# A selective-scan and router layer on eight cores: the front end's phases tied to the steps, scratch uses ahead of the sums, half of the tile transposes in bf16

### What is the reference?

```python
xn = _layernorm(x, axis=-1)                       # (4, 2048, 4096)
# selective scan, d = channel, n = 16 states
xp = einsum('bld,rd->blr', xn, x_proj_w)           # 160 columns: 128 dt, 16 B, 16 C
dt = softplus(einsum('blr,dr->bld', xp[..., :128], dt_proj_w) + dt_proj_b)
dA = exp(dt[..., None] * A)
dBx = dt[..., None] * B[:, :, None, :] * xn[..., None]
h = dA_t * h + dBx_t                              # over 2048 times
y = einsum('bdn,bn->bd', h, C_t) + D * xn
# router
logits = xn @ router_weight.T + router_bias       # 64 experts, top 8 of the softmax
ffn = xn * w_sum + w_dense @ expert_bias
out = x + y + ffn
```

### Which lines change?

The distance between row tiles goes from 27 to 24 steps, a multiple of the 8 steps of a group, so that each phase always falls on the same pair j. The phases are now listed: transposes (`TRP`), their copies two steps later (`EVP`), the spills (`SPP`), the projection's halves (`PJP`), the normalization (`NMP`). In the TensorE program the uses of the bank `scr` except `dt` come ahead of the step's sums (`pe_s`); the projection stays behind them. `pe_ut` goes from j = 4 to 5, its copy from j = 6 to 7. The router's and mean's phases move some steps back. On VectorE `dve_fin` comes before both scans of its step instead of between them. Of the eight batches of transposes of a row tile the last four are made from bf16: `act_norm` writes those 2048 columns as bf16 into the same buffer, and transposes and copies use a bf16 identity and a bf16 view of the bank. This holds for the first block's front end as well.

```diff
-FS = 27
+FS = 24
+TRP = (14, 16, 19, 22, 24, 27, 30, 32)
+EVP = tuple(ph + 2 for ph in TRP)
+SPP = tuple(ph + 3 for ph in TRP)
+PJP = ((17, 18), (20, 21), (23, 23), (25, 26), (28, 29), (31, 31), (33, 34), (36, 37))
+NMP = (12, 14, 20, 25)
...
+    def x16_of(r, p):
+        return xt_of(r)[:, p * 1024 : p * 1024 + 512].bitcast(BF16)
+    def bank16(bank):
+        return bank[:, 0 : TB // 2].bitcast(BF16)
...
@@ pe_tr
-            ti = T.transpose(out[:, m * 128 : (m + 1) * 128],
-                             xt_of(r)[:, (4 * i + m) * 128 : (4 * i + m + 1) * 128], idf[:])
+            if i < 4:
+                ti = T.transpose(out[:, m * 128 : (m + 1) * 128],
+                                 xt_of(r)[:, (4 * i + m) * 128 : (4 * i + m + 1) * 128], idf[:])
+            else:
+                ti = T.transpose(bank16(out)[:, m * 128 : (m + 1) * 128],
+                                 x16_of(r, i // 2)[:, (4 * (i & 1) + m) * 128 : (4 * (i & 1) + m + 1) * 128],
+                                 idb[:])
...
@@ tensor_program
             if q + 1 < NQ:
                 pe_b(q + 1)
+            if j == 5 and g + 1 < NG:
+                pe_ut(g + 1)
+            for r, ph in slots(q):
+                if ph in TRP:
+                    pe_tr(r, TRP.index(ph))
+                if ph == 39:
+                    pe_xt2(r)
+                if ph == 44:
+                    pe_wt(r)
             if q >= LAG:
                 pe_s(q - LAG)
             if j == 1 and g + 1 < NG:
                 pe_dt(g + 1)
-            if j == 4 and g + 1 < NG:
-                pe_ut(g + 1)
             for r, ph in slots(q):
-                if 12 <= ph < 28 and ph % 2 == 0:
-                    pe_tr(r, ph // 2 - 6)
-                if 15 <= ph < 31:
-                    pe_pj(r, (ph - 15) // 2, (ph - 15) % 2)
-                if ph == 33:
-                    pe_xt2(r)
-                if ph == 39:
-                    pe_wt(r)
+                for i in range(8):
+                    for part in (0, 1):
+                        if ph == PJP[i][part]:
+                            pe_pj(r, i, part)
...
@@ act_norm
-        A.activation(x1, x1, AF.Identity, bias=mo(r, 6), scale=mo(r, 5)).then_inc(a_n, 1)
+        x2 = x1 if p < 2 else x16_of(r, p)
+        A.activation(x2, x1, AF.Identity, bias=mo(r, 6), scale=mo(r, 5)).then_inc(a_n, 1)
...
@@ scalar_program
-            if j == 6 and g + 1 < NG:
+            if j == 7 and g + 1 < NG:
                 act_ut(g + 1)
...
-                if ph == 9:
+                if ph == 10:
                     act_chain(r)
-                if ph in (10, 13, 16, 19):
-                    act_norm(r, (ph - 10) // 3)
-                if 14 <= ph < 30 and ph % 2 == 0:
-                    act_ev(r, ph // 2 - 7)
-                if ph == 32:
+                if ph in NMP:
+                    act_norm(r, NMP.index(ph))
+                if ph in EVP:
+                    act_ev(r, EVP.index(ph))
+                if ph == 36:
+                    act_mean(r)
+                if ph == 40:
                     act_xp(r)
-                if ph == 24:
-                    act_mean(r)
-                if ph == 35:
+                if ph == 41:
                     act_xt2(r)
+                if ph == 42:
                     act_sm(r)
-                if ph == 37:
+                if ph == 44:
                     act_w(r)
-                if ph == 41:
+                if ph == 46:
                     act_wt(r)
...
@@ vector_program
-            dve_scan(q, 0)
             if j == LAG and g >= 1:
                 dve_fin(g - 1)
+            dve_scan(q, 0)
             dve_scan(q, 1)
...
-                if ph == 33:
+                if ph == 39:
                     dve_mx(r)
-                if ph == 36:
+                if ph == 41:
                     dve_w(r)
```

More of the change, by code:

```diff
@@ L52, in scratch_order @@
                 r, ph = (k + 1) * NTT + c, s - c * FS
-                if 12 <= ph < 28 and ph % 2 == 0:
-                    add(("tr", r, ph // 2 - 6))
-                if ph == 33:
+                if ph in TRP:
+                    add(("tr", r, TRP.index(ph)))
+                if ph == 39:
                     add(("xt2", r))
-                if ph == 39:
+                if ph == 44:
                     add(("wt", r))
@@ L105, in build_program @@
     idi = sb("idi", [128, 128], I32)
+    idb = sb("idb", [128, 128], BF16)
     id64 = sb("id64", [128, 64])
@@ L352, in sync_program @@
             for r, ph in slots(q):
-                if 16 <= ph < 24 and ph % 2 == 0:
-                    sp_spill(r, ph // 2 - 8)
+                if ph in SPP[:4]:
+                    sp_spill(r, SPP.index(ph))
                 if r == NTT and ph == 9:
                     sp_x(r + 1)
-                if ph == 28 and r + 2 < NK * NTT:
+                if ph == 34 and r + 2 < NK * NTT:
                     sp_x(r + 2)
-                if ph == 37:
+                if ph == 43:
                     sp_bc(r)
-                if ph == 43:
+                if ph == 48:
                     sp_wr(r)
-                if ph == 44 and r % NTT == NTT - 1:
+                if ph == 49 and r % NTT == NTT - 1:
                     sp_ws(r // NTT)
@@ L566, in act_ev @@
             A.wait_ge(p_pj, n - 1)
-        ai = A.activation(half(xn16, i & 1), src[:], AF.Copy, bias=0.0, scale=1.0)
+        ai = A.activation(half(xn16, i & 1), src[:] if i < 4 else bank16(src), AF.Copy, bias=0.0, scale=1.0)
         if i < 4:
@@ L782, in dve_ev @@
             V.wait_ge(p_pj, n - 1)
-        vi = V.tensor_copy(half(xn16, i & 1), trb[i & 3])
+        vi = V.tensor_copy(half(xn16, i & 1), trb[i & 3] if i < 4 else bank16(trb[i & 3]))
         if i < 4:
@@ L820, in vector_program @@
         V.tensor_scalar(idf[:], idi[:], 0, None, Op.is_equal)
+        V.tensor_scalar(idb[:], idi[:], 0, None, Op.is_equal)
         V.tensor_scalar(id64[0:64, :], idi[0:64, 0:64], 0, None, Op.is_equal)
```

### What does the profiler show before the change?

The page is one execution under the profiler, slowest core; times in us unless marked ns, Lnnn a source line. Parts: engine busy times, 40 slices in busy tenths (PEclk is TensorE's granted clock), DMA queues, the critical chain, the costliest instruction groups (busy, mean ns, idle before and its releaser), DMA issues.

```text
span 1602.6 us, 50532 instructions; the slowest of 8 cores (1593.9 to 1602.6 us)
## 1 busy us (share of the span) xinstructions
PE 1383.3 (86%) x18576; PEld 952.6 (59%) x18576; DVE 1386.8 (87%) x1369; ACT 1079.1 (67%) x2362; POOL 1365.7 (85%) x651
## 2 busy tenths in 40 slices
PE   0668989898988999989998898989898899989987
PEld 0446656565665666666665565656566566666664
DVE  4449898989888898989887989898988899999997
ACT  2556767677777867676768676767777765555563
POOL 1008988889897989888898898888989899999998
PEclk9779999999999999999999999999999999999999
DMA  7655222222233222322235232232122311111110
GB/s 253 157 138 178 67 82 61 88 61 81 68 114 110 68 88 54 95 64 85 61 91 126 55 78 71 65 85 54 35 68 60 115 38 41 42 41 42 41 35 15
DMA packets 124036, 126.90 MB, mean 79 GB/s; under 512 B 75346, under 2 KB 108754, under 8 KB 121554
## 3 DMA queue, kind: packets, MB, share of 16 engines
q1 hardware_dynamic: 123794, 123.66, 28.6%
HBM read 89.80 MB, written 33.82 MB: 77 GB/s over the span
## 4 chain that ended last, share of the span: by engine, by line
PE 45%; issue 17%; DVE 13%; ACT 12%; POOL 8%; DMA 3%; SPq 1%; DVEq 0%; POOLq 0%; ACTq 0%
PE be L459 17%; PE acc L488 16%; DVE ring L808 9%; POOL ring L890 6%; ACT ring L682 5%; PE scr L390 4%; PE fpj L410 3%; ACT bd L643 2%; DVE bns L754 2%; DMA xt_sb<-x 2%; PE acc L480 1%; PE scr L439 1%; POOL us L877 1%; ACT xt_sb L554 1%; ACT uts L661 1%
## 5 line engine op out<-in xcount | busy, mean ns | idle before, releaser
L808 DVE TENSOR_TENSOR_SCAN ring<-ring,hst,be 128x512 f32<-128x512 f32 x1024 | 1241.1, 1263 | 138.9 <-PE be L459 62.1
L890 POOL TENSOR_TENSOR ring<-ring,crep 128x1024 f32<-128x1024 f32 x512 | 1205.0, 2392 | 127.5 <-DVE ring L808 119.8
L682 ACT ACTIVATE ring<-dts,a_neg 128x512 f32<-128x512 f32 x1024 | 674.3, 711 | 51.1 <-DVE ring L808 51.1
L459 PE MATMUL be<-bd,uts 64*128 64x128 f32 x8192 | 601.9, 287 | 49.0 <-DVE ring L808 46.4
L459 PEld LDWEIGHTS be<-bd,uts 64*128 64x128 f32 x8192 | 505.8, 189 | 191.4 <-issue 190.2
L488 PE MATMUL acc<-ring,idf 64*64 64x256 f32 x8192 | 562.5, 390 | 37.3 <-POOL ring L890 30.8
L488 PEld LDWEIGHTS acc<-ring,idf 64*64 64x64 f32 x8192 | 279.2, 133 | 165.9 <-issue 56.2
L410 PE MATMUL fpj<-wcat,xn 128*128 128x224 bf16 x512 | 92.2, 275 | 38.0 <-ACT stg L572 34.2
L567 ACT ACTIVATE xn<-scr 128x512 bf16<-128x512 f32 x96 | 57.2, 596 | 94.0 <-PE fpj L410 82.9
L877 POOL TENSOR_TENSOR us<-dts,xnt 128x512 f32<-128x512 f32 x64 | 83.2, 1300 | 33.9 <-ACT dts L655 30.7
L667 ACT ACTIVATE hst<-ring 128x2 f32<-128x2 f32 x384 | 75.2, 196 | 42.2 <-DVE ring L808 42.0
(11 more groups left out here) (79 smaller groups left out, 485.9 us busy)
## 6 DMA issues: line engine op xcount, KB each, us to landing
xt_sb<-x SPq DMA_DIRECT2D x14, 2048.0 KB, 9.7
xns<-stg SPq DMA_DIRECT2D x128, 128.0 KB, 2.4
xnt<-xns SPq DMA_DIRECT2D x64, 256.0 KB, 3.3
crep<-bcs SPq DMA_DIRECT2D x32, 512.0 KB, 4.6
xnp<-xns SPq DMA_DIRECT2D x128, 128.0 KB, 3.3
out<-f SPq DMA_DIRECT2D x128, 128.0 KB, 2.5
ring<-wcat SPq DMA_DIRECT2D x4, 896.0 KB, 16.5
bd<-x SPq DMA_DIRECT2D x1, 2048.0 KB, 30.2
```

What stands on the lines that cost most here:

```text
L459: mi = T.matmul(be[q & 1][:, h * 512 + c * 128 : h * 512 + (c + 1) * 128], half(uts, g & 1)[h * 64 : h * 64 + 64, c * 128 : (c + 1) * 128] ...
L682: A.activation(half(aE[q % 3], i), half(dts, g & 1), AF.Exp, bias=0.0, scale=a_neg[:, n : n + 1]).then_inc(a_ex, 1)
L808: V.tensor_tensor_scan(half(hE[q % 3], i), half(aE[q % 3], i), be[q & 1].rearrange("p (t n) -> p n t", n=2)[:, i, :], hst[:, n : n + 1], O ...
L890: G.tensor_tensor(hC[q % 5], hE[q % 3], crep[:, j * 1024 : (j + 1) * 1024], Op.mult).then_inc(g_c, 1)
```

### What were the times without the change?

| what | us |
|---|---|
| median of three runs (lowest, highest) | 1606.95 (1606.03, 1607.95) |
| the profiled execution's own time | 1604.14 |
| its span on the slowest core, core 0 | 1602.6 |
| spans of the eight cores | 1593.9 to 1602.6 |
| PE busy | 1383.3 (86%) |
| DVE (VectorE) busy | 1386.8 (87%) |
| POOL (GpSimd) busy | 1365.7 (85%) |
| ACT (ScalarE) busy | 1079.1 (67%) |
| chain that ended last, by engine | PE 45%, issue 17%, DVE 13%, ACT 12%, POOL 8%, DMA 3% |

### What happened to the run time?

Run time went down by 3.4%.

| | before | after |
|---|---|---|
| median of the runs, us | 1606.58 | 1551.50 |
| lowest and highest of four | 1606.03, 1607.95 | 1550.39, 1556.22 |
| ratio, 95% interval | | 0.9661 [0.9647, 0.9674] |
| profiled execution's own time | 1604.14 | 1550.39 |
| its slowest core's span | 1602.6 | 1548.9 (core 1) |

The kernel became 3.4% faster, 55 us. The lower end of the prediction's range lay 3.5 us above the measured time.

What follows compares the result with a forecast made beforehand. GpSimd's load was taken as the floor, leaving at most some 85 us in the first three blocks. Removed waits 30 us and bf16 10, less 10 for the addition, net 30: 1577 us, range 1555 to 1603.

Steps and rivals of the forecast that it cites:

- the removed waits: First three blocks: most ScalarE waits for the projection (82.9 us) and transposes' for the bank (33.5) go; 30 us gained.
- the moved addition: VectorE, ahead of the scans: waits for the group's last sums, 0.45 us a group, 22 us over 48; counted as 10.
- TensorE's 11.6 us of waiting for it: TensorE: the sums' first matmuls would no longer wait 11.6 us for the final addition.
- bf16 gives 10 us: Tile transposes on TensorE: half in bf16 frees 20 of 62.1 us, of which perhaps 10 show.
- The floor, GpSimd's load: First three blocks, about 1120 us: GpSimd's load is about 1000 us, so at most some 85 us can be won.
- the last stretch's 97%: Last stretch, without front end: GpSimd busy 349.8 of 362 us; at that share the first three blocks need about 1035.

Runs made afterwards that it cites:

- the kernel with the collisions: Changed kernel with three of eight transpose batches per row tile one step earlier, right behind u's transposes, ScalarE's copies unmoved: 1573.9 us, ratio 0.9791.

### Why was the prediction wrong?

The forecast was faster, 1577 us, by 30 us; measured were 1551.5 us, 55 us faster. The direction and the place (waiting in the three blocks that have a front end beside them, none in the last block or in the start) were right, and the size was half. Two terms of the sum carry most of the miss of 25 us: the removed waits were taken at 30 us and gave 41, and the moved addition was charged 10 us and cost nothing that could be measured, perhaps giving 5. Point by point:

- **Main cause.** The new lists of phases, with their distance of 24 steps, are the main cause: with them alone on the kernel before, it took 1563.3 us, 41 of the 55 us. What they end is lateness of TensorE's spread. The input that ended last before a scan that had stood still was the spread for 97 of 110 us per core before, for 38 of 56 us with the phases alone, and for 19 of 35 us after the whole change (counted off in the traces, 120 to 1200 us). TensorE stopped some 49 us for the scratch bank before (120 to 1240 us) and not at all with the new phases. How much of the 41 us comes from these stops is not isolated. The nearest run puts three of a tile's eight transposes back into the step of u's transposes: TensorE stops 36 times, 36.8 us in all, and the kernel went from 1551.5 to 1573.9 us. These 22 us also hold the crowding of two sets of transposes into one step.
- **"ScalarE has room, so only a part reaches the scans: I take 30 us."** This step failed: a term of the sum that was too small, 30 us for 41, on a reading that was wrong. The prediction split the scans' idle time before into 59.8 us for TensorE's spread and 45.7 us for ScalarE, and put ScalarE's wait of 82.9 us for the projection first among the causes. Of the 45.7 us, the 33.2 us put down to ScalarE's saving of the states were waits for the spread as well, and only the decays' 12 us were ScalarE's. Its long waits were mostly slack: with the projection one step later ScalarE waited 97.6 us for it, and the kernel took 6 us more (1557.6 us). The waits for statistics and softmax, 51.6 us when put back, came with 9 us more (1560.3 us), but in that kernel too it was the spread that was later, by 18 us, behind 14.9 us of TensorE's waits for the bank. TensorE's stops, together with the crowding, cost 22 us. So "only a part" was right for ScalarE's waits and wrong for TensorE's, whose delays the scans felt. The single parts (22, 6 and 9 us) overlap, and don't add up to an account of the 41.
- **The addition ahead of the scans costs 10 us.** This step failed too. VectorE's final addition of a group does wait in its new place, 18.5 us in the three blocks or 0.39 us for each of 47, close to the 0.45 us that the prediction read from one group's timeline; and the last block, which the prediction left out, is 2 us longer (333.9 to about 336). But with the addition back between the scans TensorE's wait for it rose from 10.5 to 26.4 us and the scans' wait for TensorE from 18.3 to 36.1 us, and the kernel took 1556.3 us, not less than 1551.5, though the intervals overlap. The prediction charged the addition's wait with the other engines' times held still, and put TensorE's 11.6 us of waiting for it, which it named, at nothing in the sum.
- **bf16 gives 10 us.** With all transposes in fp32 the changed kernel took 1558.4 us, so 7 us. Near in size, by two errors that offset each other: the prediction took 20 us off TensorE, of which half would show, while 192 bf16 transposes kept TensorE busy 19.1 us and 192 in fp32 31.5 us, 12 us, of which more than half shows.
- **The uses of the bank ahead of the sums** had no price of their own in the forecast, and none was measured: with them put back behind the sums the kernel took 1550.5 us.
- **The floor, GpSimd's load**, held: it was busy 338.6 of 380 us before and 355.4 after, short of the last stretch's 97%. Part of what is left is the softmax's mask on VectorE: without it the changed kernel took 1543.3 us, 8 us less.
- **That the tiles are tied to the steps** is no gain by itself. With the distance of 24 steps instead of 27 and nothing else the kernel took 1623.2 us, 17 us more than before.

### What carries over to other kernels?

When engines run fixed programs in order, don't weigh a wait by its length but by whether it makes an input of the pacing engine late. Here 98 us of waiting on ScalarE, whose decays are ready some 4 us before their scan, came with 6 us more of the kernel's time, and 37 us of stops on TensorE, whose spread is ready 1.3 us before, with 22 us, crowding included. That the lead decides is the reading that fits; TensorE is also the fuller engine (355 of 380 us busy, ScalarE 295), and no run changed a lead by itself. Find the late input by counting off which of the needed instructions ended last: the named releaser put 33 of 110 us before, and 27 of 72 in the kernel with the collisions, on an instruction that the scan didn't need. A period that locks background work to the main loop makes every meeting of the two repeat, so choose the phases first and then lock; locked alone, the old phases cost 17 us, with TensorE behind u's copy for 50.6 us. And when an instruction is moved so that it waits, look at what its old place made others wait for before charging the wait.

### What did the runs show of the hardware?

VectorE's mask of 128x64 elements (a SCALAR_TENSOR_TENSOR with two inputs in SBUF) took 267 ns in the median before and up to 3.8 us after. The timeline of one, core 1 of the kernel after:

```profile
1153.94 6.97 POOL L915 TENSOR_TENSOR ring<-ring,crep 128x1024 f32<-128x1024 f32 x3
...
1157.13 0.14 DVE L799 RECIPROCAL smx<-mom 128x1 f32<-128x1 f32 x1
1157.19 3.81 DVE L800 SCALAR_TENSOR_TENSOR e<-xpn,smx,e 128x64 f32<-128x64 f32 x1
...
1164.10 2.37 POOL L915 TENSOR_TENSOR ring<-ring,crep 128x1024 f32<-128x1024 f32 x1 [3.19 <-DVE ring L832]
```

GpSimd's three multiplications, back to back, end at 1160.91, and the mask, which began during the second of them, ends 0.09 us after the third. Most instances end one multiplication sooner. Of the 96 masks of the eight cores in the three blocks, 86 ended within 0.1 us after the GpSimd multiplication that was running when they began, mostly 1.5 us in all, though the next one followed back to back. The other 10 lasted until the end of the next one too, nine of them 3.8 us. On core 1 these were four of twelve. What makes an instance one of the ten is open.

The Trainium skill, page "SBUF — State Buffer", section "Who interferes with whom", says that a VectorE instruction with two SBUF inputs contends with a GpSimd instruction that reads SBUF, that the shared port pair is an exclusive lock, and that the order of issue decides who blocks. By that rule the mask blocks until the running GpSimd instruction ends, and this case's traces agree for the 86 above and for the kernel before: there it took 0.27 us where GpSimd was idle or within 0.14 us of an instruction's end (in one instance it started at 604.90 and took 0.26 us, while GpSimd stood idle for the scans until 605.01), and 0.77 us where 0.69 us of one were left. The ten go beyond it. The scans read one input from PSUM and show nothing of the kind (1261 ns, 1263 before).

So the new phase put the mask into the middle of a GpSimd multiplication and turned a nearly free instruction into one that costs 8 us (the changed kernel without the mask took 1543.3 us). One step later, as in the run with the distances of statistics and softmax put back, it took 0.27 us again in all 96 instances; moving it there alone was not tried. The masks' sum goes with the spans at the ends of the range: its twelve instances took 18.1 us on core 4 (span 1538.4) and 27.4 us on core 1 (span 1548.9), and with the phases alone 10.6 us on core 4 (span 1543.4) and 21.9 us on core 3 (span 1558.8). But the six cores between took 19.3 to 20.4 us with spans of 1539.8 to 1546.2 us. That the mask makes the spread of the cores is not shown: without it the spans still lay 8.3 us apart, against 10.5 us with it.
